# Masked softmax attention: the score matmuls of two and of four heads grouped by row strip of the array, each head in a bank of its own

**Profile.** The page is one execution under the profiler, slowest core; times in us unless marked ns, Lnnn a source line. Parts: engine busy times, 40 slices in busy tenths (PEclk is TensorE's granted clock), DMA queues, the critical chain, the costliest instruction groups (busy, mean ns, idle before and its releaser), DMA issues. The chain is left out here.

```text
span 1635.2 us, 23491 instructions
## 1 busy us (share of the span) xinstructions
PE 1492.9 (91%) x7816; PEld 1099.0 (67%) x7816; DVE 1124.9 (69%) x1761; ACT 856.5 (52%) x1480; POOL 504.3 (31%) x437
## 2 busy tenths in 40 slices
PE   3899959999999968999599999689999997999998
PEld 3667738878787855677386777456666664777776
DVE  5798897566666758988877977743443434678876
ACT  3466634252534334666378888422222223788886
POOL 3287550000000033875415744500000001047454
PEclk9999979999999969999699999867777777899999
DMA  1000010000000000000000000200000000000000
GB/s 56 20 20 20 10 52 2 1 0 0 0 0 0 0 20 20 20 20 11 26 14 15 26 26 14 71 0 1 1 0 0 0 0 27 1 26 27 13 26 26
DMA packets 10387, 25.01 MB, mean 15 GB/s; under 512 B 1456, under 2 KB 4048, under 8 KB 10064
## 3 DMA queue, kind: packets, MB, share of 16 engines
q1 hardware_dynamic: 10320, 24.17, 4.5%
HBM read 23.12 MB, written 1.05 MB: 15 GB/s over the span
## 5 line engine op out<-in xcount | busy, mean ns | idle before, releaser
L244 DVE TENSOR_TENSOR m_hlo<-m_hid,m_hhi 128x512 fp32r<-128x512 f32 x412 | 454.3, 1136 | 94.3 <-ACT m_hhi L530 86.1
L388 PE MATMUL PS<-xhi,m_uphi 128*128 128x512 f32 x560 | 232.9, 416 | 3.6 <-DVE m_hid L674 2.7
L529 ACT ACTIVATE m_hid<-PS,m_raw 128x512 f32<-128x512 f32 x288 | 202.8, 704 | 45.0 <-PE PS L390 42.6
L389 PE MATMUL PS<-xlo,m_uphi 128*128 128x512 f32 x560 | 226.1, 404 | 0.0
L390 PE MATMUL PS<-xhi,m_uplo 128*128 128x512 f32 x560 | 225.4, 403 | 0.0
L341 POOL TENSOR_TENSOR m_acc<-m_acc,m_part 128x512 f32<-128x512 f32 x112 | 152.0, 1358 | 202.4 <-DVE m_part L688 200.0
L63 POOL MEMSET m_eps_ln<- 128x1 f32 x4 | 0.4, 99 | 672.6 <-POOLq L765 343.4
L530 ACT ACTIVATE m_hhi<-PS,m_raw 128x512 fp32r<-128x512 f32 x288 | 204.1, 709 | 0.0
L400 PE MATMUL PS<-m_hhi,m_dnhi 128*128 128x512 f32 x424 | 177.6, 419 | 15.0 <-DVE m_hlo L244 10.7
L401 PE MATMUL PS<-m_hhi,m_dnlo 128*128 128x512 f32 x424 | 168.6, 398 | 0.0
L402 PE MATMUL PS<-m_hlo,m_dnhi 128*128 128x512 f32 x424 | 168.1, 396 | 0.0
(11 more groups left out here) (261 smaller groups left out, 3065.0 us busy)
## 6 DMA issues: line engine op xcount, KB each, us to landing
m_raw<-in_mixB SPq DMA_DIRECT2D x18, 516.0 KB, 3.3
m_raw<-in_mixA SPq DMA_DIRECT2D x18, 388.0 KB, 3.1
a_spread<-in_spread SPq DMA_DIRECT2D x1, 1024.0 KB, 7.9
a_unit<-in_unit SPq DMA_DIRECT2D x1, 1024.0 KB, 8.8
out<-x SPq DMA_DIRECT2D x4, 256.0 KB, 2.4
h_wq<-in_hla_wq SPq DMA_DIRECT2D x1, 512.0 KB, 5.3
h_wk<-in_hla_wk SPq DMA_DIRECT2D x1, 512.0 KB, 6.1
h_wv<-in_hla_wv SPq DMA_DIRECT2D x1, 512.0 KB, 6.9
```

The source lines that it names most:

```text
L244: engine.tensor_tensor(hlo[k % 2][:, m, :], hid[k % 2][:, m, :], hhi[k % 2][:, m, :].bitcast(F32), ALU.subtract).then_inc(s_lo, 1)
L388: pe.matmul(bank, uphi[i][:, w], g["xhi"][:, group(k)], start=True, stop=False)
L389: pe.matmul(bank, uphi[i][:, w], g["xlo"][:, group(k)], start=False, stop=False)
L529: act.activation(hid[k % 2][:, m, :], src, ACT.Gelu_apprx_tanh, bias=bias)
```

**Old kernel.**

- device time, three runs: 1633.27, 1635.74, 1640.27 us; median 1635.74
- span of the profiled execution: 1635.2 us
- TensorE matmul busy, whole span: 1492.9 us (91%)
- VectorE / ScalarE / GpSimd busy: 1124.9 / 856.5 / 504.3 us
- mean granted TensorE clock, whole span: 0.906
- TensorE busy, 1201 to 1237 us (inside the attention): 35.85 of 36.00 us

**Reference program.**

```python
Qh = Q.reshape(b, t, H, DH).transpose(0, 2, 1, 3)      # b=8, t=256, H=16, DH=8; Kh, Vh alike
...
Qr = _rope(Qh, cos, sin)
Kr = _rope(Kh, cos, sin)
scores = jnp.einsum('bhqd,bhkd->bhqk', Qr, Kr) * DH ** (-0.5)
...
scores = jnp.where(causal[None, None], neg, scores)
pattern = jax.nn.softmax(scores, axis=-1)
heads = jnp.einsum('bhqk,bhkd->bhqd', pattern, Vh)
out = heads.transpose(0, 2, 1, 3).reshape(b, t, d)
return out @ W_o.T
```

**Change tried.** In the first pass the 16 units become 8. A unit now holds two heads of neighbouring strips, both blocks of 128 queries, and fills banks 6 and 7: one mask matmul for each bank, then two matmuls (one a head) of 128 keys and two of 256 keys, neighbours in different strips and banks. Queries of the first block no longer meet the keys of the second. VectorE reduces the two banks in one instruction for each block of queries, and the next unit waits for both. In the second pass the mask and maximum matmuls of four heads are issued first (in two pairs, each waiting for its banks), then four matmuls of 128 columns and four of 256, one for each strip; the masked 128x128 block is no longer computed. The order inside a turn changes on TensorE, ScalarE and VectorE.

```diff
@@ -1171,14 +1171,11 @@
                 exps(n, (1,))
                 if front:
                     split_values(n + 1, 1 - i)
-                exps(n, (2,))
+                exps(n, (2, 3))
                 if tail:
                     transposed(n - 1)
                 if front:
-                    spread_copies(n + 1, 1 - i, (0, 1))
-                exps(n, (3,))
-                if front:
-                    spread_copies(n + 1, 1 - i, (2, 3))
+                    spread_copies(n + 1, 1 - i, range(4))
                 exps(n, (4, 5, 6, 7))
                 if front:
                     maxima(n + 1, 1 - i)
@@ -1215,14 +1212,12 @@
                 dve.wait_ge(s_hi, m + 1)
                 dve.tensor_tensor(qklo[:], qk[:], qkhi[:].bitcast(F32), ALU.subtract).then_inc(s_rot, 1)
 
-            def maxima(m, bs):
-                for b in bs:
-                    qt, a, j = b % 2, b // 8, b // 2 % 4
-                    dve.wait_ge(s_s1, 16 * m + b + 1)
-                    K = P * (qt + 1)
-                    src = PS[:, 6 + b % 2, :].rearrange("p (g k) -> p g k", g=2)[:, :, 0:K]
-                    dst = nmax[:, qt, :].rearrange("p (g j) -> p g j", j=J)[:, 2 * a:2 * a + 2, j]
-                    dve.tensor_reduce(dst, src, AX.X, ALU.max, negate=True).then_inc(s_mx, 1)
+            def maxima(m, units):
+                for v in units:
+                    dve.wait_ge(s_s1, 8 * m + v + 1)
+                    for qt in range(2):
+                        dve.tensor_reduce(nmax[:, qt, 2 * v:2 * v + 2], PS[:, 6:8, qt * P:(2 * qt + 1) * P], AX.X,
+                                          ALU.max, negate=True).then_inc(s_mx, 1)
 
             def pack(m):
                 dve.wait_ge(s_mx, 16 * m + 16)
@@ -1265,12 +1260,14 @@
                 if tail:
                     residual(n - 1)
                 if front:
-                    maxima(n + 1, range(10))
+                    maxima(n + 1, range(3))
                 weighted_values(n, 0)
                 if front:
-                    maxima(n + 1, range(10, 16))
+                    maxima(n + 1, range(3, 5))
+                weighted_values(n, 1)
+                if front:
+                    maxima(n + 1, range(5, 8))
                     pack(n + 1)
-                weighted_values(n, 1)
 
             dve_norm(dve)
             dve.wait_ge(s_w, 80)
@@ -1289,7 +1286,7 @@
                 dve.memset(V[i][:, :, :, DH:DH + 1], 1.0).then_inc(s_set, 1)
             rotate(0)
             rests(0)
-            maxima(0, range(16))
+            maxima(0, range(8))
             pack(0)
             turn(0, 0, tail=False)
             with dve.Fori(0, NB // 2 - 1) as pair_of_turns:
@@ -1334,22 +1331,25 @@
                         ins = pe.matmul(dst, spreadr[:, 2 * p + 1, gr, :], qklo[:, p, :], start=False, stop=True)
                     ins.then_inc(s_spread, 1)
 
-            def scores_down(m, i, bs):
-
-                for b in bs:
-                    qt, a, j = b % 2, b // 8, b // 2 % 4
-                    if b < 2:
+            def scores_down(m, i, units):
+
+                for v in units:
+                    gr, j0 = v // 2, v % 2 * 2
+                    if v == 0:
                         pe.wait_ge(s_S, 4 * m + 4)
                     else:
-                        pe.wait_ge(s_mx, 16 * m + b - 1)
-                    bank, r = 6 + b % 2, slice(32 * j, 32 * j + 32)
-                    diag = PS[:, bank, :].rearrange("p (e k) -> p e k", e=2)[:, :, qt * P:(qt + 1) * P]
-                    pe.matmul(diag, identb[:], maskb[:, 0:2 * P].rearrange("p (e k) -> p e k", e=2),
-                              start=True, stop=False, skip_group_check=True)
+                        pe.wait_ge(s_mx, 16 * m + 2 * v)
                     for e in range(2):
-                        gr = 2 * a + e
-                        ins = pe.matmul(PS[:, bank, e * T:(e + 1) * T], S[i][r, 0, gr, qt * P:(qt + 1) * P],
-                                        S[i][r, 1, gr, :], start=False, stop=True, skip_group_check=True)
+                        diag = PS[:, 6 + e, 0:4 * P].rearrange("p (a k) -> p a k", a=2)[:, :, 0:P]
+                        pe.matmul(diag, identb[:], maskb[:, 0:2 * P].rearrange("p (a k) -> p a k", a=2),
+                                  start=True, stop=False, skip_group_check=True)
+
+                    for qt in range(2):
+                        for e in range(2):
+                            r = slice(32 * (j0 + e), 32 * (j0 + e) + 32)
+                            ins = pe.matmul(PS[:, 6 + e, qt * P:(2 * qt + 1) * P], S[i][r, 0, gr, qt * P:(qt + 1) * P],
+                                            S[i][r, 1, gr, 0:(qt + 1) * P], start=False, stop=True,
+                                            skip_group_check=True)
                     ins.then_inc(s_s1, 1)
 
             def maxima(m):
@@ -1358,28 +1358,30 @@
                     ins = pe.transpose(PS[0:32, 6, t * P:(t + 1) * P], mp[:, t, :], g["ident"][:])
                 ins.then_inc(s_mtr, 1)
 
-            def scores(n, i, b):
-
-
-                gr = b // 2
-                if b == 0:
+            def scores(n, i, gr):
+
+
+                if gr == 0:
                     pe.wait_ge(s_mT, 2 * n + 2)
-                if not (isinstance(n, int) and n == 0 and b < 2):
-                    pe.wait_ge(s_p, 8 * n + b - 1)
-                for e in range(2):
-                    j = b % 2 * 2 + e
-                    pe.matmul(PS[:, j, P:W512], unitr[:, 4 * gr + j, :], mT[i][:], start=True, stop=False,
-                              skip_group_check=True)
-                    pe.matmul(PS[:, j, P:3 * P], identb[:], maskb[:, 2 * P:4 * P], start=False, stop=False,
-                              skip_group_check=True)
-                for e in range(2):
-                    j = b % 2 * 2 + e
+                for pair in range(2):
+                    if not (isinstance(n, int) and n == 0 and gr == 0):
+                        pe.wait_ge(s_p, 8 * n + 2 * gr - 1 + pair)
+                    for j in (2 * pair, 2 * pair + 1):
+                        pe.matmul(PS[:, j, P:W512], unitr[:, 4 * gr + j, :], mT[i][:], start=True, stop=False,
+                                  skip_group_check=True)
+                        pe.matmul(PS[:, j, P:3 * P], identb[:], maskb[:, 2 * P:4 * P], start=False, stop=False,
+                                  skip_group_check=True)
+
+                for j in range(J):
                     r = slice(32 * j, 32 * j + 32)
-                    pe.matmul(PS[:, j, 0:T], S[i][r, 1, gr, P:T], S[i][r, 0, gr, :],
+                    pe.matmul(PS[:, j, P:T], S[i][r, 1, gr, P:T], S[i][r, 0, gr, P:T],
                               start=False, stop=True, skip_group_check=True)
+                for j in range(J):
+                    r = slice(32 * j, 32 * j + 32)
                     ins = pe.matmul(PS[:, j, T:2 * T], S[i][r, 1, gr, 0:P], S[i][r, 0, gr, :],
                                     start=False, stop=True, skip_group_check=True)
-                ins.then_inc(s_s2, 1)
+                    if j % 2:
+                        ins.then_inc(s_s2, 1)
 
             def values(n, i, gr):
                 pe.wait_ge(s_p, 8 * n + 2 * gr + 2)
@@ -1419,29 +1421,30 @@
                 scores(n, i, 0)
                 if tail:
                     token_major(n - 1)
-                scores(n, i, 1)
                 if front:
                     project_v(n + 1, 1 - i)
-                scores(n, i, 2)
+                scores(n, i, 1)
                 if tail:
                     transposed(n - 1)
                 if front:
                     spread_out(n + 1, (0, 1))
-                scores(n, i, 3)
                 if tail:
                     output(n - 1)
                 if front:
                     spread_out(n + 1, (2, 3))
+                scores(n, i, 2)
+                if front:
+                    scores_down(n + 1, 1 - i, (0,))
                 values(n, i, 0)
-
-                for bs, after in ((range(0, 2), lambda: scores(n, i, 4)), (range(2, 6), lambda: scores(n, i, 5)),
-                                  (range(6, 8), lambda: values(n, i, 1)), (range(8, 10), lambda: scores(n, i, 6)),
-                                  (range(10, 12), lambda: scores(n, i, 7)), (range(12, 16), lambda: values(n, i, 2))):
+                if front:
+                    scores_down(n + 1, 1 - i, (1,))
+                scores(n, i, 3)
+                for gr in range(1, G):
                     if front:
-                        scores_down(n + 1, 1 - i, bs)
-                    after()
-                values(n, i, 3)
+                        scores_down(n + 1, 1 - i, (gr + 1,))
+                    values(n, i, gr)
                 if front:
+                    scores_down(n + 1, 1 - i, range(5, 8))
                     maxima(n + 1)
 
             pe_norm(pe)
@@ -1451,7 +1454,7 @@
             project_v(0, 0)
             pe.wait_ge(s_set, SETUP)
             spread_out(0, range(4))
```

(2 more changed lines are left out.)

**After the run.** Run time went down by 2.6%.

| | before | after |
|---|---|---|
| device time, median | 1638.01 us (1633.27 to 1640.96) | 1597.57 us (1591.72 to 1598.28) |
| ratio | 1 | 0.9743, 95% interval 0.9718 to 0.9768 |
| profiled execution: time, span | not listed apart; 1635.2 us | 1591.72 us; 1589.9 us |
| TensorE matmul busy, whole span | 1492.9 us (91%) | 1393.1 us (88%) |
| mean granted clock, whole span | 0.906 | 0.935 |

The kernel became 40.4 us faster. The profiled execution after was the fastest of its four, and 8.0 us of the 45.3 us between the two spans lie ahead of the attention's first unit, in code that didn't change; so the turns are compared, not the spans.

A forecast was written before the change was run, and what follows sets the result against it. TensorE was taken as the attention's limit, busy 35.85 of 36.00 us. Net 4.2 us a turn, 29 over seven, plus 3 in the last, minus 1.5 in the prologue, about 31 us saved: 1603 us, range 1576 to 1626.

The forecast's parts named there:

- The clock was taken as unchanged: Attention turns: clock low for about 22 us of a turn; paired strips holding it high longer would save another 20-30 us.
- the sum of 4.2 us a turn: Attention turn: 10.1 us saved by both passes less 5.9 us of added waits, net 4.2 us, 29 over seven turns.
- The waits that the change adds to TensorE's list: Attention turn, TensorE: waits for reduces, packing, later copies and exponentials cost 5.9 us a turn.
- the reduces of both banks and the packing of the maxima: After the last `values`: two waits of about 1.25 us, a third before packing, and the packing, about 4.4 us.
- later copies and exponentials: Attention turn: these add some 1.5 us to the cost.
- A new first-pass unit: First pass: two masks, a short pair and a long pair take 0.75 us at high clock or 1.2 at low.
- the first pass's saving: First pass: 16 units at 15.6 us become eight at 8.7 us, saving 6.9 us a turn.
- the eight score matmuls of a group of four heads: Second pass: each of four groups takes 0.3 us at high clock or 0.55 at low, 1.4 us a turn together.
- its term of 3.2 us a turn: Second pass: eight steps, 4.6 us, become four, 1.4 us, saving 3.2 us a turn.
- The way to slower: Attention turns: new pauses keep the clock low throughout, some 10 us each, +40 in all, 1676 us; chance of slower 0.06.
- Ahead of the first turn: Prologue of the attention: the change loses 1.5 us.
- the last turn: Last turn of the attention: the change saves 3 us.

**Why the prediction was right, and where its reasons were not.**

It said 1603 us, from 31 us saved; 1597.57 was measured, 40.4 us less than before, inside the range of 1576 to 1626. That the total came so near is partly luck: it is a sum of wrong terms that made up for each other.

The main cause of the gain is the clock. TensorE, the limit, spent 21.2 us of each 37.8 us turn at 1.2 GHz before and 7.6 of 31.8 after; by the factor of 1.64 between the times of one unit at the two levels that is an estimated 5.3 us or more of the 6.0 a turn. That one-strip matmuls lower the clock was shown by running those of the first pass over all 128 rows in the kernel before: the clock stayed at 1.00 and the kernel took 1542.07 us. That the new order is what shortens the low spell was shown by two kernels with the same matmuls in a turn, old first pass and grouped second pass: in the old order the clock was 0.74 and the time 0.9860 of that before, in the new order 0.91 and 0.9733. In the old order the clock fell in the middle of a turn and stayed low to its end. In the new order the first pass's last matmuls stand at the end of the turn, the clock falls there, and it is high again soon after the start of the next turn (low from 1212.5 to 1219.0 us, with a turn starting at 1216.0).

The Trainium skill, "TensorE: Matmul & The Clock Gate", section "What's actually happening", says that the clock follows how busy TensorE has been. By the engine's busy time this case doesn't agree: TensorE was busy 20.30 of 20.30 us at a clock of 0.50 in the kernel before, and 173.2 of 177.4 us at 1.00 with the same matmuls over full rows.

The steps one by one:

- The clock was taken as unchanged, and its rise named only as something that might take off another 20 to 30 us. This is the step that failed: the sum of 4.2 us a turn was worked out at the old mixture of clocks, and 6.0 was measured, of which the clock gave 5.3 or more.
- The waits that the change adds to TensorE's list were forecast at 5.9 us a turn, and 6.0 was measured. The parts were off in opposite directions: 4.4 forecast and 5.2 measured for the reduces of both banks and the packing of the maxima, 1.5 and 0.8 for later copies and exponentials.
- A new first-pass unit was put at 0.75 us at the high clock, and took that. But the prediction counted 6.9 us a turn as the first pass's saving, at the mostly low clock of before; at the high clock it is 0.64·16-0.75·8 = 4.2 us. It goes into the waits for VectorE, 36.5 us in seven turns or 5.2 a turn (1.3 with the old first pass). With the first pass put back as it was the kernel took 1590.04 us, against 1597.57 with it: nothing is left of that gain.
- For the eight score matmuls of a group of four heads in the second pass 0.3 us was forecast at the high clock, and 0.43 measured. Even so this grouping was worth nearly its term of 3.2 us a turn, or more: added alone to the kernel before it brought 1637.49 down to 1615.61 us and a turn from 37.8 to 35.2, and added to the new order with the old first pass, 1620.39 down to 1590.04. The matmuls alone explain 0.43·4 = 1.7 us a turn at the high clock; the rest is probably low time that they no longer cause, which no run shows apart.
- The way to slower, pauses that keep the clock low through the whole turn, didn't come: with the pauses the clock rose from 0.72 to 0.88. With the reduces cut to 16 keys and the waits down to 2.4 us a turn it rose further, to 0.95, and the kernel took 1555.46 us; so the pauses are at least a cost, and may also hold the clock down a little.
- Ahead of the first turn 1.5 us were to be lost, and 3.0 were (18.1 and 21.1 us from the first unit on). In the last turn, which has no first pass, 3 us were to be saved; it took 26.8 us instead of 23.2, at a clock of 0.75 instead of 1.00 and with 1.5 us more of waiting for ScalarE. That turn has no first pass before either, and its clock fell all the same; the forecast had left the clock out.
- Two slips of arithmetic changed little: four groups of which two run low make 1.7 us and not 1.4, and 31 us off 1635.74 is 1605, not 1603.

The new order by itself, both passes old, gave 1620.39 us (0.9899). The parts are thus, as ratios to before: order 0.9899; second pass's grouping in the old order 0.9860; the two together 0.9733; with the first pass regrouped as well 0.9743. Left open: why the clock falls just where it does. With the old units spaced in pairs, the last pair at the turn's end, and nothing else changed the kernel took 1639.8 us (1.0027), so no simple rule of spacing or of place explains it; a pause at the turn's end doesn't either, for that kernel had the same one as the new order with the old first pass (9.2 us over seven turns). And whether one-strip work or the pauses bring the clock down at the end of a turn of the new kernel wasn't separated.

**What to carry to other kernels.**

Before pricing the matmuls that a change removes, look where in a turn the granted clock is low and what stands ahead of it; a stretch of matmuls on a quarter of the rows can cost much through the clock, and moving it can be worth more than shortening it (here 1.0% for the order alone, nothing for the first pass's regrouping). Which place helps has to be tried: spacing the same matmuls evenly gave nothing. When a regrouping fills all the banks of a stage at once, the double buffering is gone: price the wait for the reader beside the saving, for here the two were about equal (3.9 us of added waits a turn, 4.2 saved). A sum that comes out right may still hold two wrong terms; undo each part alone.

**What the runs showed of the hardware.**

- A 256-column score matmul on one strip of 32 rows, followed by another on the same strip, took 0.21 us at the high clock; over all 128 rows the unit of three fell from 0.64 to 0.36 us, 0.12 each. Fewer rows made it slower, not faster. The Trainium skill, "TensorE: Matmul & The Clock Gate", section "The mechanism", has weight loads overlap with running matmuls only when the row groups differ; by it, matmuls on one strip wait for their weights. The trace agrees for strips: two heads from neighbouring strips took 0.75 us a unit and two from one strip 0.97. It doesn't for full rows, which share all their row groups and still took 0.12 us each; why those are faster stays open.
- The clock can be at 1.2 GHz with TensorE busy all the time (20.3 us in a row before), and at 2.4 GHz with it busy 82% (24 us after).
- The same instructions took 33.3 us in one turn and 41.6 in its neighbour, by the clock alone (0.91 and 0.66).
